# Dense products head by head, four counted groups ahead of the first turn, and an operand of the second layer in PSUM

### Which function is being tuned?

```python
def gat(h, src, dst, W, att_src, att_dst, bias):      # 8 heads of 16
    h = (h @ W).reshape(n, H, C)
    e = leaky_relu(a_src[src] + a_dst[dst], 0.2)
    ex = exp(e - segment_max(e, dst)[dst])
    alpha = ex / segment_sum(ex, dst)[dst]
    return segment_sum(h[src] * alpha[:, :, None], dst).reshape(n, H * C) + bias

def rgcn(h, src, dst, etype, norm, weight, w_comp, loop_weight, h_bias):
    W_rel = einsum('rb,bdf->rdf', w_comp, weight)     # 32 relations, 8 bases
    agg = segment_sum(h[src] * norm, etype * n_nodes + dst)
    return relu(einsum('rnd,rdf->nf', agg, W_rel) + h_bias + h @ loop_weight)

h = maximum(layernorm(x), 0.0)
x = x + gat(h, ...)
h = maximum(layernorm(x), 0.0)
x = x + rgcn(h, ...)
return x
```

### What was edited?

- Products go head by head: a pass is one window of 512 destinations and one head (16 passes of 25 products) instead of up to three heads side by side (6 passes). The values of the next head are spread in the tenth product of a pass, into the other of two PSUM banks. ScalarE copies each head's sums out by itself.
- The first four of the counted groups are counted before the message of turn 0, and turn 0 has the other four.
- In the turns after the last product, the sums of the previous turn and the sums of a block come before the scores of the next turn on TensorE.
- Eight clears of the table of the second layer, in the late turns, go from VectorE (memset) to ScalarE (a scaled copy).
- The second layer's comparison reads the block numbers as float from two PSUM banks (`block_p`) instead of as 16-bit integers from SBUF (`block_at`); the coefficients go to bank 5 for it.

```diff
@@ -43,8 +43,12 @@
 DW = 512
 NW = 2
 DB = NW * DW // P
-PASSES = [(w, heads) for w in range(NW) for heads in ((0, 1, 2), (3, 4, 5), (6, 7))]
-PRODUCTS = [(n, b, j, h) for n, (w, heads) in enumerate(PASSES) for b in range(NB) for j, h in enumerate(heads)]
+
+PASSES = [(w, h) for w in range(NW) for h in range(H)]
+PRODUCTS = [(n, b) for n in range(len(PASSES)) for b in range(NB)]
+SPREAD_AT = 9
+
+BEFORE = 4
 NPROD = len(PRODUCTS)
 RING = 8
 LOS = 4
@@ -81,21 +85,9 @@
 TURNS = schedule()
 
 
-def last_of_pass(n):
-    return max(k for k, product in enumerate(PRODUCTS) if product[0] == n)
-
-
-def spread_free(n, j):
-
-    return max((k + 1 for k, product in enumerate(PRODUCTS) if product[0] < n and product[2] == j), default=0)
-
-
-SPREADS = [(n, j) for n, (w, heads) in enumerate(PASSES) for j in range(len(heads))]
-
-
 def parts(t):
 
-    items = TURNS[t]
+    items = TURNS[t][BEFORE:] if t == 0 else TURNS[t]
     a, b = -(-len(items) // 3), -(-2 * len(items) // 3)
     return items[:a], items[a:b], items[b:]
 
...
@@ -437,6 +430,8 @@
...
+
+        block_p = bank(0, CW).rearrange("p (b e) -> p b e", b=CB)
...
@@ -451,16 +446,14 @@
             return 6 if g < WINDOW_READY and g % 2 else 7
 
 
-        EARLY = sum(1 for t in START if t <= DENSE_END)
-
         def sums_at(p):
-            return 5 * 512 if p < EARLY else (2 + (p % 2 if p < IN_LOOP else p - IN_LOOP)) * 512
+            return (4 if p < IN_LOOP else 2 + p - IN_LOOP) * 512
 
         def h1_at(p):
-            return 5 * 512 if p < EARLY else 4 * 512 if p < NB - 1 else 6 * 512
+            return (5, 4, 6)[max(0, p - IN_LOOP + 1)] * 512
 
         def hl_at(p):
-            return 5 * 512 if p < NB - 1 else 7 * 512
+            return (5 if p < NB - 1 else 7) * 512
 
         def pairs(eng, step):
 
@@ -490,6 +483,14 @@
 
         def gathered0(gi):
             return (gi // SL + 1) * 16 * G - (16 * (G - S_LAST) if gi == NS - 1 else 0)
+
+
+        DONE = LATE[0] - 1
+        CLEARED = {DENSE_END + 1: (0, NP), DENSE_END + 2: (NP, 2 * NP), DENSE_END + 3: (RINGAT, RHSAT),
+                   DENSE_END + 4: (RHSAT, DSOAT), NS - 5: (DSOAT, MISC), NS - 4: (HWAT, HWAT + DONE * ROW0),
+                   NS - 3: (AGG, AGG - AGG_LO + DONE * P), NS - 2: (PLANE, PLANE + DONE * P)}
+        LAST_CLEARED = ((AGG - AGG_LO + DONE * P, PLANE), (PLANE + DONE * P, HWAT), (HWAT + DONE * ROW0, RINGAT),
+                        (MISC, B * NP))
 
         CONST_DMAS = 8
         EDGE_DMAS = 7
@@ -775,16 +776,21 @@
                 nc.scalar.activation(rhs[:, g % 2], rhs[:, g % 2], ACT.Relu, scale=-1.0, bias=1.0).then_inc(s_rha, 1)
 
             def dense_sums(k):
-                n = PRODUCTS[k][0]
-                w, heads = PASSES[n]
-                if k == last_of_pass(n):
+                n, b = PRODUCTS[k]
+                if b == NB - 1:
+                    w, h = PASSES[n]
+                    rows = slice(32 * (h % 4), 32 * (h % 4) + 32)
                     act.wait_ge(s_dn, k + 1)
-                    for half in range(2):
-                        rows = [32 * (h % 4) for h in heads if h // 4 == half]
-                        if rows:
-                            last = nc.scalar.copy(dso[rows[0]:rows[-1] + 32, half, w * DW:w * DW + DW],
-                                                  bank(6, DW)[rows[0]:rows[-1] + 32])
-                    last.then_inc(s_ev, 1)
+                    nc.scalar.copy(dso[rows, h // 4, w * DW:w * DW + DW], bank(6, DW)[rows]).then_inc(s_ev, 1)
+
+            def clear(t):
+
+                act.wait_ge(s_dn, NPROD)
+                act.wait_ge(s_vm, 5 * sum(1 for start in START if start <= t))
+                act.wait_ge(s_a0, 4 * t)
+                lo, hi = CLEARED[t]
+                nc.scalar.activation(big[:, lo:hi], ones[:, 0:1].to_broadcast([P, hi - lo]), ACT.Copy,
+                                     scale=0.0).then_inc(s_zero, 1)
 
             def root_b(p):
                 root(p + NC + 1, slice(0, 1))
@@ -855,6 +861,8 @@
                             high_of = g + 1
                     if t in START:
                         root_b(START.index(t))
+                    if t in CLEARED:
+                        clear(t)
                 part_sums(NS - 1)
             with act.If(general > 0):
                 with act.Fori(0, T) as t:
@@ -1139,15 +1147,15 @@
                                         op=ALU.add).then_inc(s_cad, 1)
 
             def product(k):
-                n, b, j, h = PRODUCTS[k]
-                w = PASSES[n][0]
+                n, b = PRODUCTS[k]
+                w, h = PASSES[n]
                 if b == 0:
-                    dve.wait_ge(s_vl, SPREADS.index((n, j)) + 1)
+                    dve.wait_ge(s_vl, n + 1)
                 if k % (NPROD // NW) == 0:
                     dve.wait_ge(s_cad, CG if w else WINDOW_READY)
                 if k >= RING:
                     dve.wait_ge(s_dn, k - RING + 1)
-                nc.vector.scalar_tensor_tensor(out=ring[:, k % RING, :], in0=bank(2 + j, DW),
+                nc.vector.scalar_tensor_tensor(out=ring[:, k % RING, :], in0=bank(2 + n % 2, DW),
                                                scalar=hw[:, b, ROWF + h:ROWF + h + 1],
                                                in1=cnt[:, b, w * DW:w * DW + DW], op0=ALU.max,
                                                op1=ALU.mult).then_inc(s_pp, 1)
@@ -1186,17 +1194,6 @@
                 nc.vector.tensor_tensor(
                     out=oh1[:], in0=oh1[:], in1=wgt[:, gi * G:gi * G + G].unsqueeze(2).to_broadcast([P, G, W1]),
                     op=ALU.mult).then_inc(s_v1, 1)
-
-
-            DONE = LATE[0] - 1
-            CLEARED = {DENSE_END + 1: (0, NP), DENSE_END + 2: (NP, 2 * NP), DENSE_END + 3: (RINGAT, RHSAT),
-                       DENSE_END + 4: (RHSAT, DSOAT), NS - 5: (DSOAT, MISC), NS - 4: (HWAT, HWAT + DONE * ROW0),
-                       NS - 3: (AGG, AGG - AGG_LO + DONE * P), NS - 2: (PLANE, PLANE + DONE * P)}
-            LAST_CLEARED = ((AGG - AGG_LO + DONE * P, PLANE), (PLANE + DONE * P, HWAT), (HWAT + DONE * ROW0, RINGAT),
-                            (MISC, B * NP))
-
-            def clear(lo, hi):
-                nc.vector.memset(big[:, lo:hi], 0.0).then_inc(s_zero, 1)
 
             def late_outputs():
 
@@ -1264,6 +1261,10 @@
                 dve.wait_ge(s_ids, 7)
                 dve.wait_ge(s_v2, 4)
                 dve.wait_ge(s_sv, 4)
+                for g in range(BEFORE):
+                    high_one_hot(g)
+                    if g:
+                        count(g - 1)
                 for t in range(NS):
                     if t == NS - 1:
                         add0(t - 1)
@@ -1291,13 +1292,12 @@
                                 add0(t - 1)
                             if t in START:
                                 output_b(START.index(t))
-                    if t in CLEARED:
-                        clear(*CLEARED[t])
                 add0(NS - 1)
                 late_outputs()
                 places1(0)
+                nc.vector.tensor_copy(block_p, block_at).then_inc(s_bp, 1)
                 for lo, hi in LAST_CLEARED:
-                    clear(lo, hi)
+                    nc.vector.memset(big[:, lo:hi], 0.0).then_inc(s_zero, 1)
                 nc.vector.memset(mark[:, 0:1], 0.0).then_inc(s_l0, 1)
                 dve.wait_ge(s_zero, len(CLEARED) + len(LAST_CLEARED))
             with dve.If(general > 0):
@@ -1371,7 +1371,7 @@
                 dve.wait_ge(s_v1, gi * 2 + 2)
                 nc.vector.tensor_tensor(
                     out=sel1[:, s], in0=oh1[:].unsqueeze(2).to_broadcast([P, G, B, W1]),
-                    in1=bank(1, G * B).rearrange("p (t b) -> p t b", t=G).unsqueeze(3).to_broadcast([P, G, B, W1]),
+                    in1=bank(5, G * B).rearrange("p (t b) -> p t b", t=G).unsqueeze(3).to_broadcast([P, G, B, W1]),
                     op=ALU.mult).then_inc(s_sel, 1)
 
             def picks(gi, s, chunks):
@@ -1386,7 +1386,7 @@
                         dve.wait_ge(s_xm, gi * NC - NC + c + OHS + 1)
                     nc.vector.tensor_tensor(out=ohx[:, c % OHS],
                                             in0=srcx[s % 2][:, c, :].unsqueeze(1).to_broadcast([P, CB, P]),
-                                            in1=block_at, op=ALU.is_equal).then_inc(s_xo, 1)
+                                            in1=block_p, op=ALU.is_equal).then_inc(s_xo, 1)
 
             def picked(gi, s):
 
@@ -1490,6 +1490,7 @@
                 split_low(3)
                 split_low(4)
                 dve.wait_ge(s_low, NC)
+                dve.wait_ge(s_bp, 1)
                 picks(0, 0, range(NC))
                 select1(0, 0)
                 picked(0, 0)
@@ -1616,22 +1617,23 @@
                               stop=(j == S0 - 1))
                 last.then_inc(s_cm, 1)
 
-            def spread_values(n, j):
-                w, heads = PASSES[n]
-                if spread_free(n, j):
```

(52 more changed lines are left out.)

### Where does the old version spend its time?

One profiled execution on the slowest core, in us unless ns is written; L12 is line 12 of the kernel. 1 busy time (PEld: TensorE's weight loads), 2 busy tenths in 40 slices (PEclk: granted clock), 3 DMA queues, 4 the chain that ended last, 5 costly groups with the idle time before them and its releaser, 6 DMA issues.

```text
span 1723.8 us, 28369 instructions
## 1 busy us (share of the span) xinstructions
PE 1339.5 (78%) x8020; PEld 821.6 (48%) x8020; DVE 1223.2 (71%) x2844; ACT 660.5 (38%) x1707; POOL 1223.3 (71%) x1277
## 2 busy tenths in 40 slices
PE   4267788888888888653898887888878888788886
PEld 2123332323333333332566665666656666566665
DVE  7578898787899798765776666566665656566663
ACT  3478776877511112222432223232233322333221
POOL 3377777777777677752777777777777777777774
PEclk8677799878989899755899999899989999999998
DMA  3333333333333233321332223322233222332231
GB/s 108 76 72 75 75 76 75 74 74 75 76 72 79 67 77 79 76 64 27 83 80 75 72 74 83 78 75 73 73 83 78 74 72 75 83 78 73 72 77 46
DMA packets 144216, 128.17 MB, mean 74 GB/s; under 512 B 54323, under 2 KB 122675, under 8 KB 144052
## 3 DMA queue, kind: packets, MB, share of 16 engines
q0 software_dynamic: 40192, 86.90, 20.7%
q1 hardware_dynamic: 103428, 39.31, 8.7%
q10 hardware_dynamic: 432, 0.07, 0.0%
HBM read 120.92 MB, written 5.22 MB: 73 GB/s over the span
## 4 chain that ended last, share of the span: by engine, by line
POOL 40%; issue 15%; DVE 9%; PE 4%; SPq 2%; DMA 1%; DVEq 1%; ACT 1%; POOLq 0%; ACTq 0%
POOL work L661 40%; DVE big L1150 5%; PE ps L1635 1%; SPq L540 1%; DVE big L1121 1%; SPq L538 1%; PE ps L1595 1%; DVEq L1113 1%; DMA w_sb<-vtab 1%; SPq L536 0%; PE ps L1623 0%; DVE work L1106 0%; PE ps L1584 0%; PE ps L1602 0%; ACT ohT L746 0%
## 5 line engine op out<-in xcount | busy, mean ns | idle before, releaser
L661 POOL DMA_INDIRECT work<-table,src_i x706 | 685.5, 971 | 258.8 <-issue 214.8
L652 POOL DMA_INDIRECT work<-table,src_i x550 | 522.0, 949 | 218.5 <-issue 165.6
L1752 PE MATMUL ps<-keep,work 128*128 128x384 bf16 x2525 | 455.9, 332 | 2.0 <-DVE work L1387 1.3
L1765 PE MATMUL ps<-work 128*128 128x128 f32 x1616 | 241.8, 313 | 144.2 <-DMA work<-table,src_i 136.3
L1752 PEld LDWEIGHTS ps<-keep,work 128*128 128x128 bf16 x2525 | 252.6, 103 | 149.5 <-issue 8.9
L1635 PE MATMUL ps<-big 128*17 128x512 f32 x800 | 279.9, 672 | 52.5 <-DVE big L1150 47.9
L1765 PEld LDWEIGHTS ps<-work 128*128 128x128 f32 x1616 | 226.9, 223 | 170.7 <-issue 166.4
L1150 DVE SCALAR_TENSOR_TENSOR big<-ps,big 128x512 f32<-128x512 f32 x400 | 273.3, 742 | 2.8 <-PE ps L1623 1.6
L1408 DVE TENSOR_TENSOR big<-big,ps 128x128 f32 x404 | 116.4, 288 | 199.8 <-PE ps L1765 158.4
L898 ACT ACTIVATE ohT<-typ_f,row_f 128x128 f32<-128x128 int32 x202 | 70.0, 394 | 395.9 <-PE ps L1740 379.2
L1387 DVE TENSOR_TENSOR work<-selfs,proj 128x640 bf16<-128x640 int16 x250 | 117.0, 488 | 53.6 <-PE ps L1752 46.5
(11 more groups left out here) (187 smaller groups left out, 1465.8 us busy)
## 6 DMA issues: line engine op xcount, KB each, us to landing
work<-table,src_i POOLq DMA_INDIRECT x1256
typ_f<-typ_r SPq DMA_DIRECT2D x202, 64.0 KB
dstb<-dst_r SPq DMA_DIRECT2D x138, 64.0 KB
w_sb<-vtab SPq DMA_DIRECT2D x552, 1.0 KB
dstb<-src_r SPq DMA_DIRECT2D x101, 64.0 KB
table<-big SPq DMA_DIRECT2D x5, 360.0 KB, 3.8
out<-work SPq DMA_DIRECT2D x25, 64.0 KB
table<-keep SPq DMA_DIRECT2D x23, 64.0 KB
```

The source lines that it names most:

```text
L652: nc.gpsimd.indirect_dma_start(out=g0[:, gi % SL, t, :], out_offset=None, in_=table0, in_offset=bass.IndirectOffsetOnAxis(ap=src_i[:, tile ...
L661: nc.gpsimd.indirect_dma_start(out=g1[:, s, t, :], out_offset=None, in_=table1, in_offset=bass.IndirectOffsetOnAxis(ap=src_i[:, gi * G + t ...
L1752: last = mm(cols((6 + s % 2) * 512, 3 * D), ohx[:, c % OHS, j, :], split[:, b].rearrange("p k c -> p (k c)"), start=(b == 0), stop=(b == N ...
L1765: last = mm(cols((2 + s % 2) * 512 + t // S1 * B * W1, B * W1), g1[:, s, t, :], sel1[:, s % 2, t].rearrange("p b w -> p (b w)"), start=(t ...
```

### How long did it take before?

| | before |
|---|---|
| time, median of 3 runs | 1722.64 us (1716.88 to 1723.73) |
| profiled execution, its own time | 1725.64 us |
| its span in the profile | 1723.8 us |
| mean granted TensorE clock | 0.864 |
| busy: TensorE, VectorE, ScalarE, GpSimd | 1339.5, 1223.2, 660.5, 1223.3 us |
| gathers, first layer | 67.5 to 763.3 us, 550 |
| gathers, second layer | 807.4 to 1707.6 us, 706 |
| VectorE busy between 1000 and 1300 us | 186.60 of 300 us |
| share of GpSimd's gathers of the second layer in the chain that ended last | 40%, and 15% "issue" |

### Faster or slower?

New time over old: 1.0194, so slower.

The changed kernel takes 1754.43 us (median of 4 runs, 1750.07 to 1758.82) against 1722.39 us of the kernel before in the same job: ratio 1.0194, 95% interval 1.0168 to 1.0220. It is slower, by 1.9%; the interval leaves open whether by more or less than 2%. The profiled execution has a span of 1748.2 us, 24.4 us more than before.

What follows compares the result with a forecast made beforehand. The second layer, bound by GpSimd issuing 706 gathers, was taken as the largest term. The sum was 1722.6 - 15 (gathers) - 3 (first layer's end) = 1704.6, rounded to 1704 us, between 1690 and 1718.

Steps and rivals of the forecast that it cites:

- GpSimd's gathers of the second layer lose a disturbance: Second layer: gathers beside VectorE's 16-bit comparison slow down; a float PSUM operand ends that, up to 19 us, 15 taken.
- The comparison grows to 0.8 us and stays beside the path: Second layer: VectorE's comparison takes 0.8 us instead of 0.49, 1.65 us more per group, VectorE busy 62%, off the path.
- Products head by head lose the overlap of three column groups on TensorE, but also the stalls where a pass changes; I call that 0.: First layer, TensorE: overlap of three column groups lost, stalls at pass changes saved, counted together as 0.
- The four early counts bring little: First layer: little expected from four early counts; the count that ends the first turn stays near 106 us.
- At the first layer's end a clear of 1.66 us and a score product leave the chain, 3 us: First layer's end: a clear of 1.66 us and a score product leave the chain before the last outputs, 3 us.
- The strongest way to the slower side: Second layer: costlier comparisons make VectorE and TensorE need 9.3 us per group, not 8.9; 37 us slower, 1760; slower's chance 0.09.

### Why was the prediction wrong?

The forecast was 1704 us and faster; measured were 1754 us, 1.9% slower than the 1722 us of before, outside the range of 1690 to 1718.

The main cause of the slowdown: with products head by head, all neighbouring products (128x17 by 128x512, fp32) write to the same 32 output partitions, and TensorE runs them one behind the other. Before, two or three heads side by side wrote to different ranges of 32 partitions and overlapped: three ready products of three heads took 1.21 us together, and three of one head take 2.75 us now. In the middle of a row a product costs TensorE 0.86 us, more than the 0.67 us in which VectorE makes its factor, the weighted table (six in 4.0 us). That made TensorE, not VectorE, the engine that sets the pace of the 49 turns with products, and these took 548.1 us instead of 503.2, 45 us more. VectorE's wait for TensorE's sums of the turns doubled there, from 40.0 to 80.6 us in the same 500 us. It is shown from both sides. The changed kernel, altered only so that neighbours write to two ranges alternately (it leaves the sums of the second range out of the output), took 1707.9 us, and its turns with products 503.8 us. The kernel before with all products sent to one range, which mixes the heads' sums, took 1776.2 us against 1719.1, its turns with products 554.5 us.

The steps, as the prediction put them:

- GpSimd's gathers of the second layer lose a disturbance when VectorE's comparison reads one operand from PSUM, 15 us. Right in size, and the edited operand is what does it. They went from 971 to 948 ns, and the second layer from 916.4 to 900.3 us, 16 us less. The kernel before with the comparison from PSUM alone took 1701.6 us against 1719.1. The Trainium skill, page "SBUF — State Buffer", section "SBUF: two separate sides", says that VectorE and GpSimd share a pair of SBUF ports, which a VectorE instruction with two SBUF inputs holds against GpSimd work that reads SBUF. This case's traces agree in direction: with both inputs in SBUF gathers average 971 ns, with one input in PSUM 947 ns. No run here separates the place of the operand from its type and from the comparison's shorter time with two 16-bit inputs (485 against 814 ns), since the change altered them together.
- The comparison grows to 0.8 us and stays beside the path. Right: 814 ns measured, 0.33 us more, as taken. The working gave less (1220 ns scaled from 1024 to 640 elements is 0.76 us, and 0.8 less 0.49 is 0.31), so the exact match is luck. VectorE's busy time between 1000 and 1300 us went from 186.6 to 241.9 us, and the second layer was still 16 us shorter.
- "Products head by head lose the overlap of three column groups on TensorE, but also the stalls where a pass changes; I call that 0." This is the step that failed. Both effects were named and neither was priced, although the page of the kernel before warned of the first: 800 matmul records (two for each product) of 672 ns are 538 us, yet they covered only 279.9 us of busy time, 0.35 us for each record. In the trace after, records of one range also follow each other before the last one's modelled end, but only every 0.43 us, so 800 in a row need at least 344 us even at the full clock. Measured without the overlap were 374.1 us, so 94 us more work for an engine that had been busy 85% of these turns (427.8 of 505 us between 200 and 705 us), and only about 77 us of idle time to put it into: at least 17 us longer by this sum, and 45 us as measured. What the change of passes cost before was small: VectorE's idle time before all 400 factors is 2.8 us on the page before.
- The four early counts bring little. Right as far as the runs show: the tenth turn was reached at 193.6 to 195.1 us in the three traces with them and at 194.3 to 197.6 us in the three without, which overlap, and the kernel with all parts but the products was no faster than the one with the comparison alone.
- At the first layer's end a clear of 1.66 us and a score product leave the chain, 3 us. Not found: the stretch from turn 59 to the second layer's first gather is 1.0 us shorter. The clears left VectorE, but on ScalarE they stand ahead of the copy that the next sums wait for, and five of them, 13.5 us, lie on the chain. Whether they would cost time if taken off it was not tried; with all parts but the products the last nine turns took 91.6 us, against 90.2 to 91.1 us in the three traces with the clears on VectorE and the old order there.
- The strongest way to the slower side was put in the second layer: 9.3 us for a group instead of 8.9, by VectorE's longer comparisons, 1760 us. The 9.3 us were not worked out from any row. The measured time came near, but by luck: the second layer got shorter, and the loss was the term called 0 in the first layer.

What stays open is a rest of 6 us between the changed kernel with two alternating ranges (1707.9 us) and the kernel before with the comparison alone (1701.6 us). In their two traces the turns with products differ by 5.5 us (503.8 and 498.4 us), but the old order took 498.4 to 503.4 us in three traces, so these traces do not show that two ranges are slower than three. The last nine turns took 93.2 us with two ranges and 90.2 us with the comparison alone; what makes that difference was not tried.

### What carries over to other kernels?

The matmuls here have 17 output partitions and write to one range of 32 (a column group), and it is their neighbours in the program's order that decide whether they overlap: beside one that writes to another range they do, behind one that writes to the same range they do not. Before changing a loop order, divide the busy time of such matmuls on the page by their count: where that is less than the distance at which such matmuls follow each other in one column group (0.35 us in the kernel before against 0.43 us in one group here), the order in force buys overlap that a new order can lose. If an order head by head is wanted for other reasons, let neighbouring products go to different groups and add the partial sums at the end. Here the alternation gave back 44 us of the turns with products (548.1 to 503.8 us); the kernel of that trial did not copy and add the second range's sums, so what this costs is not in the number.

### What did the runs show of the hardware?

Records in one column group start one every 0.43 us at the full granted clock (the idle time between their weight loads is 0.33 us, and a load takes 0.10 us), though each lasts 0.59 us; a product of two records thus takes 0.86 us. TensorE's weight loads after, timeline:

```profile
502.26 0.10 PEld L1637 LDWEIGHTS ps<-big 128*17 128x17 f32 x1 [0.33 <-issue]
502.69 0.10 PEld L1637 LDWEIGHTS ps<-big 128*17 128x17 f32 x1 [0.33 <-issue]
503.12 0.10 PEld L1637 LDWEIGHTS ps<-big 128*17 128x17 f32 x1 [0.33 <-issue]
```

Six ready records over three groups took 1.21 us in all, and six in one group 2.75 us; four over two groups took 1.13 us, and four in one group 1.89 us. The Trainium skill, page "TensorEngine Tiling (Array Packing)", section "Key Properties", says that different tiles can execute weight loads and matmuls in parallel; these traces agree, at column groups of 32 and with no more than the output's partitions telling the group. It was also not expected that a busier TensorE is granted more clock here: with products in one group it was busy 92% of the turns with products at a granted clock of 0.97 (507.5 of 550 us), and in the kernel before 85% at 0.89. The kernel before with all products in one group was granted 0.97 as well, and the changed kernel with two alternating ranges 0.94 (200 to 700 us). That the higher clock hid part of the loss is likely, but no run shows how much.
